# An attention stage and a mixture of experts in one kernel: five early expert units in place of two

## The diff under test

Five units run ahead of the plan instead of two: two of expert 0 from rows of batches 0 to 17, then three of expert 2, two from the same rows and the third from rows up to batch 23. Both experts get gaps in their ranks and pads ahead, and at least four units each; the order of work is then expert 2 to its end, expert 0, and the others. Expert 2's weights are loaded two batches earlier and mostly split within the attention. The results of the first four units lie in buffers of their own (`yo_early`, in space of the attention's context), and VectorE has no wait there on GpSimd's additions. The weights and row numbers of a unit come by a second transfer straight into a ring of eight, no longer by a GpSimd copy out of `hg` into one of four. The last group's ranks and its parts C and D move into the first unit, the base rows of batches 18 to 31 into the first three. Later weight loads are issued by ScalarE's queue, an expert's first rows are asked for ahead of the pads of others, and before a fallback unit the next rows are transposed earlier.

```diff
-EARLY = 2
-GAP = EARLY * UNIT
+
+ORDER = (0, 2, 1, 3, 4, 5, 6, 7)
+SEQ = (ORDER[1], ORDER[0]) + ORDER[2:]
+
+FIRST, SECOND = 2, 3
+EARLY = FIRST + SECOND
+GAP = SECOND * UNIT
 PITCH = CAP + GAP + 2 * UNIT
+RING = 8
...
-            8: (("E", 3), ("E", 4)), 14: (("E", 5),)}
+            8: (("E", 3), ("E", 4)), 14: (("E", 5),), 20: (("E", 6), ("E", 7)), 26: (("E", 8), ("E", 9))}
...
-        r_tot = ps_y[:, 16:16 + E + 1]
-        r_early = ps_y[:, 0:1]
+        r_tot = ps_r[:, 400:400 + E + 1]
+        r_early = ps_y[:, 0:E]
...
+        yo_early = cx_sb[:, 2:4, :].rearrange("p s c -> p (s c)")[:, 0:(EARLY - 1) * 2 * H].rearrange("p (u c d) -> p u c d", u=EARLY - 1, c=2)
...
                 if b == 3:
-                    load_expert(0)
-                if b == 17:
+                    load_expert(sp, 0)
+                if b == 15:
                     sp.wait_ge(s["w_split"], 6)
-                    load_expert(1)
+                    load_expert(sp, 1)
...
+            def load_unit(g, row):
+                if isinstance(g, int):
+                    if g:
+                        sp.wait_ge(s["gT_ps"], g + 1)
+                    slot = g % RING
+                else:
+                    sp.wait_ge(s["gT_ps"], sp.snap(g + 1))
+                    sp.wait_ge(s["unit_out"], sp.snap(g + 1))
+                    settle(sp, s["settled"])
+                    slot = sp.snap(g & (RING - 1))
+                rows = payload[bass.ds(row, UNIT), :].rearrange("(p c) d -> p c d", c=2)
+                sp.dma_start(hg[:], rows).then_inc(s["hg_in"], 16)
+                at = ring[:, slot] if isinstance(slot, int) else ring[:, bass.ds(slot, 1)].rearrange("p o c w -> p (o c) w")
+                with nc.allow_non_contiguous_dma(reason="64 B of weights and row number per row"):
+                    sp.dma_start(at, rows[:, :, H:PAY]).then_inc(s["hg_in"], 16)
+
+            def rows_landed(before_row):
+                for i in range(HR):
+                    sp.wait_ge(sc_out[i], 16 * 2 * len(range(i, before_row, HR)))
+
+            rows_landed(LATE)
+            load_unit(0, PITCH * ORDER[0])
+            for t in ROWS_AT[B - 1]:
                 store_base(t)
-
-            def load_unit(g, row):
-                sp.wait_ge(s["gT_ps"], g + 1 if isinstance(g, int) else sp.snap(g + 1))
-                sp.wait_ge(s["exr_ok"], g + 1 if isinstance(g, int) else sp.snap(g + 1))
-                settle(sp, s["settled"])
-                sp.dma_start(hg[:], payload[bass.ds(row, UNIT), :].rearrange("(p c) d -> p c d", c=2)).then_inc(s["hg_in"], 16)
-
-            for i in range(HR):
-                sp.wait_ge(sc_out[i], 16 * 2 * len(range(i, GROUPS[INNER][0], HR)))
-            for g in range(EARLY):
-                load_unit(g, g * UNIT)
-            for t in range(GROUPS[INNER][0], B):
+            load_unit(1, PITCH * ORDER[0] + UNIT)
+            for t in range(LATE, GROUPS[INNER][0]):
                 store_base(t)
+            load_unit(2, PITCH * ORDER[1])
+            for t in range(GROUPS[INNER][0], 28):
+                store_base(t)
+            load_unit(3, PITCH * ORDER[1] + UNIT)
+            rows_landed(GROUPS[INNER][0])
+            for t in range(28, B):
+                store_base(t)
+            load_unit(4, PITCH * ORDER[1] + 2 * UNIT)
...
+            n = sp.value_load(n_i[0:1, 0:1], min_val=SECOND + 1, max_val=(CAP + GAP) // UNIT)
+            rows_landed(B)
...
+                if kind == "E" and k == 0:
+                    sp.wait_ge(tail_in[SEQ[0]], 16)
+                    with sp.Fori(SECOND, n) as i:
+                        load_unit(sp.snap(i + FIRST), sp.snap(i * UNIT + PITCH * SEQ[0]))
+                elif kind == "E":
+                    done = FIRST if k == 1 else 0
+                    n = sp.value_load(n_i[0:1, k:k + 1], min_val=done + 2, max_val=(CAP + (GAP if k == 1 else 0)) // UNIT)
+                    first = sp.snap(cumulated(k) + cut)
+                    sp.wait_ge(tail_in[SEQ[k]], 16)
+                    load_unit(first, PITCH * SEQ[k] + done * UNIT)
+                    prepare(k - 1)
+                    with sp.Fori(1, sp.snap(n - done) if done else n) as i:
+                        load_unit(sp.snap(first + i), sp.snap(i * UNIT + PITCH * SEQ[k] + done * UNIT))
...
-            def extras(g):
-                pool.wait_ge(s["hg_in"], 16 * (g + 1) if isinstance(g, int) else pool.snap(g * 16 + 16))
-                settle(pool, s["settled"])
-                slot = g % 4 if isinstance(g, int) else pool.snap(g & 3)
-                gp.tensor_copy(ring[:, bass.ds(slot, 1), :, :].rearrange("p o c w -> p (o c) w"), hg[:, :, H:PAY]).then_inc(s["exr_ok"], 1)
-
             for t in range(LATE, B):
                 scatter_rows(t)
-                if t in EXTRAS_AT:
-                    extras(EXTRAS_AT[t])
...
+                    pool.wait_ge(s["hg_in"], 32 * (g + 1))
...
+            pool.sem_inc(s["yo_free"], EARLY)
             pool.sem_inc(s["fyo_free"], 1)
             own.restart()
+            for u in range(EARLY - 1):
+                scatter(u, u, yo_early[:, u], sidx_now, yo_ok, added)
+                landed(u, added, None)
             pool.wait_ge(s["plan_ok"], 1)
-            cut, lo = 0, 0
+            cut, lo = 0, EARLY - 1
...
-                        extras(pool.snap(g + 2))
                         landed(u, added, "yo_free")
...
+            unit(0, 0, bases=tuple(range(LATE, GROUPS[INNER][0])), splits=(4, 5))
+            unit(1, 0, bases=tuple(range(GROUPS[INNER][0], 28)))
+            unit(2, 0, bases=tuple(range(28, B)))
+            for u in range(3, EARLY):
+                unit(u, 0)
             act_e.wait_ge(s["plan_ok"], 1)
...
+                    if k + 3 < E:
+                        act_e.wait_ge(s["w_split"], 6 * (k + 2))
+                        load_expert(act_e, k + 3)
...
+                if j == INNER - 2:
+                    for e, units in ((ORDER[0], FIRST), (ORDER[1], FIRST)):
+                        own.link(v.tensor_scalar(gap[:, 0:1], r_early[:, e:e + 1], -1.0, float(units * UNIT), ALU.mult, ALU.add))
+                        own.link(v.tensor_scalar(shift[:, e:e + 1], gap[:, 0:1], 0.0, None, ALU.max))
...
+                if j == INNER - 1:
+                    e = ORDER[1]
+                    own.link(v.tensor_scalar(gap[:, 0:1], r_early[:, e:e + 1], -1.0, float(SECOND * UNIT), ALU.mult, ALU.add))
+                    own.link(v.tensor_tensor(shift[:, e:e + 1], gap[:, 0:1], shift[:, e:e + 1], ALU.max))
...
-            add_x(31)
-            stats2(31)
-            args2(30)
-            part_D(INNER - 1)
-            scales2(30)
-            for part in ("A", "N", "B", "C", "D"):
-                parts[part](INNER)
-            own.restart()
...
+                if isinstance(u, int):
+                    dve.wait_ge(s["hg_in"], 32 * u1)
+                    scales, to = ring[:, u % RING], yo_early[:, u]
+                else:
+                    g = dve.snap(u + cut)
+                    slot = dve.snap(g & (RING - 1))
+                    dve.wait_ge(s["hg_in"], dve.snap(g * 32 + 32))
+                    dve.wait_ge(s["yo_free"], u1)
...
+                        for part in between.get(f, ()):
+                            part(INNER)
...
+            add_x(31)
+            stats2(31)
+            args2(30)
+            part_D(INNER - 1)
+            scales2(30)
+            part_A(INNER)
+            next_hT(1)
+            part_N(INNER)
+            part_B(INNER)
+            unit(0, 0, None, between={0: (part_C,), 2: (part_D,)}, splits=(4, 5))
+            unit(1, 0, ORDER[0])
+            own.restart()
...
-            next_hT(1)
-            unit(0, 0, None)
...
+            unit(2, 0, ORDER[0])
+            for u in range(3, EARLY):
+                unit(u, 0, ORDER[1])
+            cut, lo = 0, EARLY
...
+                    next_hT(dve.snap(lo + k + 2))
                     product_fallback(k + 1)
-                    weigh(FBLOCKS[k], dve.snap(lo - 1), cut)
+                    weigh(SEQ[FBLOCKS[k]], dve.snap(lo - 1), cut)
...
-            ranks1(INNER)
-            ranks2(INNER)
-            mm(r_tot, ones[0:S, :], pre2[:, GROUPS[INNER][1], 0:E + 1].bitcast(F32), True, True).then_inc(s["tot_ps"], 1)
...
+                    if f == ranks_at:
+                        ranks2(INNER)
...
             next_hT(0)
             pe.wait_ge(s["w_split"], 6)
-            unit(0, 0, 0, None)
+            ranks1(INNER)
+            unit(0, 0, 0, None, ranks_at=2)
             unit(1, 0, 0, 0)
+            pe.wait_ge(s["w_split"], 12)
+            unit(2, 0, 1, 0)
+            for u in range(3, EARLY):
+                unit(u, 0, 1, 1)
             pe.wait_ge(s["plan_ok"], 1)
-            cut, lo = 0, 0
+            cut, lo = 0, EARLY
```

More of the change, by code:

```diff
@@ L39 @@
 FBLOCKS = (1, 3, 5)
-MAXU = 40
+MAXU = 48
 PARTS = ((0, 0), (0, 1), (1, 0))
 LN_EPS, RMS_EPS = 1e-5, 1e-6
-INNER = len(GROUPS) - 1
+INNER = 4
 LAST = [b0 + g - 1 for b0, g in GROUPS]
```

(137 more changed lines are left out.)

60 lines of the change are left out of this document (23 added, 37 removed).

## What the kernel has to compute

```python
# x (32,112,256), ctx (32,375,256), fp32; the tokens are N = 32*112 = 3584
def xattn(x, ctx):                       # per batch, no softmax
    qp, kp, vp = LN(x) @ Wq.T + bq, ctx @ Wk.T + bk, ctx @ Wv.T + bv   # 64, 64, 256 wide
    return sigmoid(qp @ kp.T / 8) @ vp
x = x + tanh(g_xattn) * xattn(x, ctx)

def ffn(h):                              # h = LN(x) as (N, 256)
    w, e = top_k(softmax(h @ Wr), 2)     # 8 experts
    pos = rank of each (token, choice) within its expert, in order of rows
    keep = pos < 1024                    # capacity
    expert_e(r) = (gelu(rms(r, norm_e) @ Wg[e]) * (rms(r, norm_e) @ Wu[e])) @ Wd[e] + r   # F = 512
    combined = h + sum over both choices of w * expert_e(h) * keep
    fout = (gelu(rms(h, f_norm) @ fWg) * (rms(h, f_norm) @ fWu)) @ fWd + h                # F = 128
    return where(a choice was not kept, fout, combined)
out = x + tanh(g_ffn) * ffn(LN(x))
```

## Baseline

| | before |
|---|---|
| median of 3 runs | 506.79 us (504.23 to 507.16) |
| profiled execution, its own time | 504.25 us |
| span in the profile | 502.5 us |
| TensorE, matmuls busy | 432.2 us (86%) |
| VectorE busy | 297.6 us (59%) |
| ScalarE busy | 243.8 us (49%) |
| GpSimd busy | 228.5 us (45%) |
| mean granted TensorE clock over the span | 0.947 of full |
| granted clock, 180 to 200, 200 to 220, 240 to 250 us | 0.75, 0.50, 0.76 |

### Its profile

How to read it: one execution, slowest core, us unless ns; L and a number is a source line. 1 busy time by engine, 2 the same in 40 slices (tenths; PEclk the granted TensorE clock), 3 DMA queues, 4 the chain that set the end, 5 groups by cost and what they waited for, 6 DMA issues and landing times.

```text
span 502.5 us, 10877 instructions
## 1 busy us (share of the span) xinstructions
PE 432.2 (86%) x3442; PEld 401.2 (80%) x3442; DVE 297.6 (59%) x941; ACT 243.8 (49%) x576; POOL 228.5 (45%) x301
## 2 busy tenths in 40 slices
PE   2999999999999980186799689999989999899990
PEld 1788888887878870175799689999989899899990
DVE  2345677676676767426457266575565585584550
ACT  3656765665666644044336254464454463363440
POOL 3232333575765755675143253434444442535442
PEclk9999999999999995579799889999999999999996
DMA  8796655698788763355665635645638344434342
GB/s 268 232 324 220 218 186 169 225 323 295 235 265 260 220 203 94 120 152 172 187 166 109 183 54 121 177 80 149 132 62 226 74 65 110 64 69 69 62 61 24
DMA packets 41020, 80.73 MB, mean 161 GB/s; under 512 B 6000, under 2 KB 26352, under 8 KB 40816
## 3 DMA queue, kind: packets, MB, share of 16 engines
q1 hardware_dynamic: 29120, 64.31, 40.1%
q0 software_dynamic: 11712, 15.67, 17.7%
q10 hardware_dynamic: 144, 0.21, 0.1%
HBM read 60.58 MB, written 25.44 MB: 171 GB/s over the span
## 4 chain that ended last, share of the span: by engine, by line
PE 60%; DVE 13%; DMA 11%; issue 6%; ACT 3%; POOL 2%; SPq 1%; POOLq 1%; DVEq 0%; ACTq 0%
PE bank L1073 57%; DMA out<-yo,sidx_now 3%; DMA out<-base 3%; DMA hg<-payload 2%; PE bank L1195 2%; POOL payload L466 2%; DVE avT L764 1%; ACT base L601 1%; DMA x_sb<-x 1%; DMA payload<-pad 1%; DMA out<-yo_fb,sidx_fb 1%; PE bank L1088 1%; DVE x L744 1%; DVE stat L748 1%; ACT avT L582 1%
## 5 line engine op out<-in xcount | busy, mean ns | idle before, releaser
L507 POOL DMA_INDIRECT out<-yo,sidx_now x54 | 85.2, 1579 | 59.5 <-DVE yo L968 48.5
L1073 PE MATMUL bank<-hgT,wg_sb 128*128 128x256 f32 x648 | 95.8, 285 | 7.3 <-DVE hgT L956 7.2
L1073 PE MATMUL bank<-hgT,wu_sb 128*128 128x256 f32 x648 | 94.6, 283 | 0.0
L1073 PEld LDWEIGHTS bank<-hgT,wg_sb 128*128 128x128 f32 x648 | 85.3, 193 | 8.7 <-DVE hgT L956 6.9
L1073 PE MATMUL bank<-wd_sb,act 128*128 128x256 f32 x648 | 89.3, 287 | 1.3 <-DVE act L991 1.2
L1073 PEld LDWEIGHTS bank<-hgT,wu_sb 128*128 128x128 f32 x648 | 84.6, 192 | 0.0
L1073 PEld LDWEIGHTS bank<-wd_sb,act 128*128 128x128 f32 x648 | 81.6, 193 | 2.1 <-DVE act L991 2.1
L678 ACT ACTIVATE gel<-bank 128x256 f32<-128x256 f32 x108 | 41.3, 383 | 85.6 <-PE bank L1073 83.6
L987 DVE TENSOR_TENSOR bank<-gel,bank 128x256 f32<-128x256 f32 x108 | 46.1, 427 | 51.1 <-ACT gel L678 47.5
L466 POOL DMA_INDIRECT payload<-hrow,slot_i x64 | 61.2, 956 | 32.2 <-issue 18.2
L674 ACT ACTIVATE act<-bank 128x256 fp32r<-128x256 f32 x108 | 41.2, 382 | 36.5 <-DVE bank L987 35.5
(11 more groups left out here) (181 smaller groups left out, 687.4 us busy)
## 6 DMA issues: line engine op xcount, KB each, us to landing
cx_sb<-cx SPq DMA_DIRECT2D x31, 872.0 KB, 5.0
hg<-payload SPq DMA_DIRECT2D x31, 272.0 KB, 3.0
payload<-pad SPq DMA_DIRECT2D x9, 544.0 KB, 4.4
x_sb<-x SPq DMA_DIRECT2D x32, 112.0 KB, 5.0
out<-base SPq DMA_DIRECT2D x32, 112.0 KB
raw_g<-wg SPq DMA_DIRECT2D x5, 512.0 KB, 5.4
raw_u<-wu SPq DMA_DIRECT2D x5, 512.0 KB, 6.6
raw_d<-wd SPq DMA_DIRECT2D x5, 512.0 KB, 6.9
```

The lines of the kernel that those rows point to most:

```text
L507: gp.indirect_dma_start(out=out, out_offset=bass.IndirectOffsetOnAxis(ap=idx[:, i:i + 1], axis=0), in_=src[:, i, :], in_offset=None, compu ...
L1073: return t_e.matmul(o, l, r, start=first, stop=last)
```

## Expected

The prediction took the seam between attention and experts, where TensorE idles and waits for rows, to bound the kernel: 506.8 - 17 + 4 - 5 + 2, about 491 us, range 482 to 501.

## Timing with the edit

The edit cost 1.8% of the run time.

The changed kernel takes 516.01 us (median of 4 runs, 515.23 to 516.75) where the kernel before takes 506.9 us (now 4 runs): a ratio of 1.0177, with an interval of 1.014 to 1.0213. It is slower, by some 9 us. The profiled execution took 515.42 us, with a span of 513.5 us against 502.5.

A forecast was written before the change was run, and what follows sets the result against it.

The forecast's parts named there:

- GpSimd's arrears: Early units' additions to the output: late rows sent until about 230 us, then about 7 us per unit; plus 4 us.
- The seam itself: Between attention and experts: first unit starts at about 200 us, third near 226 instead of 242.9; minus 17 us.
- The stall at 278 us: TensorE's stall on a 4.87 us load should mostly go, with two experts' weights resident; minus 5 us.
- Two for the weights: Within the attention, splitting a second expert's weights was to cost about 2 us.
- The other side: Row gaps add up to two units of 8.9 us, GpSimd backlog takes the rest: 513 us; slower given 0.04.

## Looking back

### Why the prediction was wrong

The prediction was 491 us: 17 us off the seam between attention and experts, 4 given back to GpSimd, 5 off a stall at 278 us, 2 for weights split within the attention. It measured 516.01 us, 25 more.

**Main cause: GpSimd's arrears, forecast at 4 us, are worth 13.5.** With the additions of the first four units left out, and nothing else altered, the kernel took 502.49 us. The step that failed is "each early unit then costs two issues of 1.58 us and the landing, about 7 us, and the sixth unit's result must wait": the mechanism is right, its size isn't. The prediction took GpSimd to be done with the late rows (those of batches 18 to 31, which it still sends to `payload`) by about 230 us; it was at 241.6, since it stood still for 8.35 us until the last group's routing, now within the first unit, was through. Its first addition came at 244.45 us, where the kernel before has it at 234.19. And a unit took 6.9 us only once; beside the pads and 1.5 MB of weights others took 9.0 to 10.8. TensorE, 16 us ahead by then, waited 12.5 us for the sixth unit's result to be let into the one buffer. Own buffers for four results only put the meeting off: the additions are a queue that must be worked through before the fifth buffer comes free. The end of the wait follows GpSimd's start: in three runs (the weights' load two batches later, the last routing sooner, and both with the old order before a fallback unit) it started its additions 3.9, 4.9 and 8.7 us sooner, and the transposes behind the wait came 3.9, 4.8 and 8.2 us sooner. The wait itself stayed at 12.3 to 12.9 us, as TensorE came forward too.

No run tried another queue for these additions. The Trainium skill, DMA: Bandwidth & Descriptors, section "SWDGE vs HWDGE vs iDMA", says that a transfer that adds to its destination is for GpSimd alone, and its section "Rules for kernel authors", that such an addition must have landed before another to the same bytes. The trace agrees in so far as all 54 additions of expert units are GpSimd's, each unit's behind the landing of the unit before. Two units of one expert hold different tokens, though, so that rule alone would let their additions overlap; this was not tried either.

**The seam itself: right in total, partly by luck.** The third unit was to start near 226 us instead of 242.9. It started at 231.92 us, and the attention had ended 5.6 us later than before; counted from there it gained 16.5 us, for 17 forecast. The first unit's products started 12.8 us behind the attention's end (12.2 forecast), and the first two units took 25.8 us (26 forecast). But the first was to take 17 us as TensorE would run at its slow pace, with the routing hidden behind it. The granted clock was 0.69 of full speed from 206 to 214 us and 0.95 from 214 to 222, and what that saved went into 4.35 us of waits for VectorE, 3.21 of them behind the routing.

**The stall at 278 us: right, but worth nothing here.** The load that held up TensorE there before, for 5 us by the forecast, is mostly gone: between the sixth and the seventh transposes the change gains 4.4 us. They were handed to the wait for GpSimd.

**Two for the weights: too small, and wrong in cause.** The splits themselves cost nothing that shows. The load of 1.5 MB at batch 15 met a context and a base row's store: with it at batch 17 again the kernel took 512.45 us, 3.6 us less. The rest of the 5.6 us by which the attention ended later is not the change's (last section).

**Not priced at all: the order before a fallback unit.** The change transposes the next rows ahead of the last unit's down products, and the prediction has no term for it. These transposes wait for rows that have only just been asked for, ahead of the products whose result GpSimd needs: with the old order the kernel took 511.81 us, 4.2 us less. Without early additions and with the old order it took 498.76 us, so the two add up.

**The other side.** The strongest way to a slower kernel was to be two more units, with the backlog on GpSimd taking the rest of the gain. There were no more units, 31 loads in both. The backlog did take the gain; what made the kernel slower than before came on top.

**What stays open.** Of the 25 us between forecast and measurement, 9.5 are the arrears (13.5 less the 4), 4.2 the order before a fallback unit and 1.6 the weights' load. About 10 us were not isolated by any run. They lie late: from the 13th unit's transposes on the change loses another 11 us, 6.5 of them by the 14th, just behind the first fallback unit. The traces show GpSimd's chain there once more. In the changed kernel its additions for the fallback unit and the two units behind it start at 316.66, 327.56 and 337.93 us, 10.9 and 10.4 us apart; in the kernel before at 298.06, 306.05 and 314.69, 8.0 and 8.6 apart. In the changed kernel a pad (asked for at 319.3 us) and the next 1.5 MB of weights (from 326.6 us, now on ScalarE's queue) travel beside the first two of them, and the chain of waits has landings of 6.45 and 6.66 us:

```profile
318.89 6.45 DMA out<-yo_fb,sidx_fb
...
329.43 6.66 DMA out<-yo,sidx_now
```

In the kernel before, pad and weights were asked for only at 311.2 and 311.9 us, when the first two of these had all but landed. This is read from the traces; no run moved these transfers.

With the weights' load, the fallback order and the last routing undone, and five early units kept, the kernel took 503.48 us, just under the kernel before measured beside it (0.9958, 0.9921 to 0.9995). It still waits 12.9 us for the sixth unit's result.

### What to carry to other kernels

If early work feeds a queue that is served in order, date the queue's first and last service, with everything that still stands ahead of it, before booking the early start: here TensorE's 16 us came to nothing, as GpSimd's queue began 10 us later than before. Buffers for a burst help only if the server catches up before they run out. Where an engine would wait for a transfer that has only just been asked for, let it first finish the products that others wait for: here that order was worth 4.2 us.

### What the runs showed of the hardware

The same first 38 matmuls of the attention, from about 13 us on, took 6.04 to 6.14 us in three of the eight profiles (the kernel before, the one with the early additions left out, the one with the last routing sooner) and 8.83 to 8.95 in the five others, with a granted clock of 1.00 in the records of this stretch either way. It puts 2 to 3 us into an execution, and doesn't go with any edit, so differences of that size between two profiles show nothing by themselves; of the 5.6 us by which the attention ended later, 2.2 were there by the first batch.

An indirect addition of 128 rows keeps GpSimd 1.56 us on average in the changed kernel (46 of them in its page). It is the wait behind a unit's two that varies, from 2.46 to 6.25 us in the changed kernel between 255 and 280 us. It goes with what else is on its way: counted from the first issue, a unit's two had landed after 5.7 and 5.6 us where nothing large travelled beside them (issued at 253.42 and 280.89 us), and after 7.8 and 8.7 us beside pads (244.45 and 260.31) and 7.9 beside 1.5 MB of weights (270.13). The kernel before has 5.7 (259.83) and, beside weights, 8.3 (249.72).
